# A relational graph layer with 144 sorted supers in place of 140, and signs for the fetches at more places of TensorE's stream

**Trace summary.** The page is one execution under the profiler, slowest core; times in us unless marked ns, Lnnn a source line. Parts: engine busy times, 40 slices in busy tenths (PEclk is TensorE's granted clock), DMA queues, the critical chain, the costliest instruction groups (busy, mean ns, idle before and its releaser), DMA issues.

```text
span 1062.9 us, 39145 instructions
## 1 busy us (share of the span) xinstructions
PE 1007.2 (95%) x15421; PEld 708.1 (67%) x15421; DVE 937.8 (88%) x2773; ACT 463.8 (44%) x1157; POOL 689.1 (65%) x647
## 2 busy tenths in 40 slices
PE   2998999889999999999999999999999999999996
PEld 1445677667777766777776777777777777777765
DVE  7765889999999999999999999999999999999983
ACT  3876444334444434444444444444444444444441
POOL 1230777666677776677777677777777777777720
PEclk9998999999999999999999999999999999999999
DMA  7698222222222212222222222222222222222212
GB/s 196 250 397 326 67 67 70 64 66 67 65 68 68 69 46 64 68 67 67 67 69 67 66 68 68 67 68 68 66 68 68 68 68 67 68 68 67 67 33 62
DMA packets 41738, 93.69 MB, mean 88 GB/s; under 512 B 14571, under 2 KB 14573, under 8 KB 41556
## 3 DMA queue, kind: packets, MB, share of 16 engines
q1 hardware_dynamic: 13850, 42.12, 12.0%
q0 software_dynamic: 19776, 20.29, 10.6%
q10 hardware_dynamic: 7930, 28.76, 7.0%
HBM read 63.52 MB, written 27.59 MB: 86 GB/s over the span
## 4 chain that ended last, share of the span: by engine, by line
PE 62%; DVE 22%; issue 7%; ACT 4%; DMA 3%; DVEq 1%; ACTq 1%; POOL 0%; SPq 0%; POOLq 0%
PE ps L1281 26%; PE ps L1264 19%; DVE u L946 11%; PE ps L1308 6%; ACT u L602 3%; DVE u L936 3%; PE ps L1324 2%; PE ps L1173 2%; DVE spreadv L858 2%; DMA table<-u 1%; PE ps L1197 1%; DMA w_cat<-weight 1%; DVE rank L820 1%; PE ps L1164 1%; DVE ranks L818 1%
## 5 line engine op out<-in xcount | busy, mean ns | idle before, releaser
L529 POOL DMA_INDIRECT u<-table,row_idx x583 | 629.3, 1079 | 269.2 <-issue 115.7
L672 ACT CAST u<-ps 128x384 bf16<-128x384 f32 (+1 forms) x630 | 282.8, 462 | 438.1 <-PE ps L1264 422.5
L1281 PE MATMUL ps<-u 64*64 64x512 bf16 (+1 forms) x7280 | 425.9, 375 | 0.0
L946 DVE TENSOR_SCALAR u<-iota_key,z_sb 128x512 bf16<-128x512 f16 x1190 | 366.5, 376 | 11.1 <-PE ps L1281 6.8
L1264 PE MATMUL ps<-parts,u 128*128 128x192 bf16 x3430 | 319.6, 247 | 0.5 <-ACT key_p L592 0.5
L1281 PEld LDWEIGHTS ps<-u 64*64 64x64 bf16 x7280 | 194.2, 106 | 159.9 <-issue 11.2
L1264 PEld LDWEIGHTS ps<-parts,u 128*128 128x128 bf16 x3430 | 275.5, 98 | 22.4 <-issue 21.3
L936 DVE TENSOR_SCALAR u<-u,node_id 128x1152 bf16<-128x1152 f16 (+2 forms) x420 | 183.8, 493 | 0.0
L681 ACT COPY u<-ps 128x512 f32<-128x512 f32 x140 | 75.2, 589 | 91.4 <-PE ps L1281 91.4
L966 DVE TENSOR_TENSOR accT<-accT,ps 128x32 f32 x238 | 44.5, 187 | 59.2 <-DVE accT L966 24.1
L812 DVE TENSOR_TENSOR u<-iota_slot,rank 128x896 f16<-128x896 f16 x70 | 76.4, 1092 | 2.4
(11 more groups left out here) (131 smaller groups left out, 635.7 us busy)
## 6 DMA issues: line engine op xcount, KB each, us to landing
u<-rel_dram SPq DMA_DIRECT2D x70, 544.0 KB
table<-u ACTq DMA_DIRECT2D x24, 1024.0 KB, 5.2
u<-table,row_idx POOLq DMA_INDIRECT x583
rel_dram<-rel_row SPq DMA_DIRECT2D x70, 4.2 KB
x_sb<-x SPq DMA_DIRECT2D x2, 448.0 KB
out<-h_sb SPq DMA_DIRECT2D x3, 224.0 KB
out<-h_sb ACTq DMA_DIRECT2D x3, 224.0 KB
msg_x<-table,spill_row POOLq DMA_INDIRECT x35
```

The lines of the kernel that those rows point to most:

```text
L529: pool.indirect_dma_start(out=msg_p[:, b, j, :], out_offset=None, in_=table, in_offset=bass.IndirectOffsetOnAxis(ap=row_idx[:, j, m:m + 1] ...
L672: act.copy(msg_s[:, u % MB, 0:width, :].rearrange("p q c -> p (q c)"), ps[gather_bank(u)][:, 0:width * ROW]).then_inc(s_gev, 1)
L946: dve.tensor_scalar(khot[:, v % KR, :], iota_key[:, :], z_sb[:, n % 3, 1, q:q + 1], None, ALU.is_equal).then_inc(s_khot, 1)
L1281: last = pe.matmul(ps[3 + a][half * D:(half + 1) * D, keys], msg_s[rows, u % MB, q % 2, part * D:(part + 1) * D], khot[rows, v % KR, keys] ...
```

**Starting point.**

- time, median of 3 runs: 1064.99 us (1063.71 to 1069.54)
- the profiled execution's own time: 1064.58 us
- span of its trace: 1062.9 us
- TensorE matmuls, busy: 1007.2 us (95%)
- VectorE, busy: 937.8 us (88%)
- GpSimd, busy: 689.1 us (65%)
- ScalarE, busy: 463.8 us (44%)
- mean granted clock of TensorE: 0.992

**Computes.**

```python
# N = 6250 nodes, D = 64 features, E = 200000 edges sorted by dst, R = 16 relations
h = relu(layernorm(x))                       # no scale, no shift
msg = sum over r of (h[src] * (etype == r)) @ weight[r]    # each edge: h[src] @ weight[etype]
out = x + segment_sum(msg, dst, num_segments=6250)
```

**Patch.** The sorted way takes 144 supers (72 pairs); the gathered way is left with 93 sets of 555 tiles, and the spilled fetches become 36. The planning becomes a function that is run twice: first with the sets spread evenly over the pairs, to place the fetches and the sums, and then with each pair's own sums in it, to choose the signs. Signs may now also stand at the matmuls of the sort (turn excepted), of the gathered sums, and at the third part of the sums. The allowance from a fetch to its use goes from 5.0 to 7.0 us of the plan, the least distance of two signs from 1.2 to 1.4.

```diff
-    NS, SJ, SQ, SK, SW, GR = 140, 7, 17, 3, 32, 4
+    NS, SJ, SQ, SK, SW, GR = 144, 7, 17, 3, 32, 4
...
+    def way(sums_in):
+        spots, starts, now = [], [], 0.0
+        def series(us, n):
+            spots.extend(now + us * (i + 1) for i in range(n - 1))
+            return now + us * n
+        for i, (n, c) in enumerate(STREAM):
...
+            if turned(n, c) is not None:
+                now = series(0.025, SJ) + 0.2
+            if spilled(n, c) is not None:
+                now = series(0.044, SJ)
...
+            for m, at in zip(sums_in[n], sum_at):
+                if c == at:
+                    now = series(0.06, len(tiles_of(m)))
+            if permuted(n, c) is not None:
+                now = series(0.03, SJ)
+            if ranked(n, c) is not None:
+                now = series(0.065, SJ)
+            if n >= 2 and n % 2 == 0 and c == weigh_at:
+                now = series(0.13, R)
+        return spots, starts + [now]
...
-    FIRST, LAST, LANDED, LEAST = 0.0, now - 24.0, 5.0, 1.2
+    LANDED, LEAST = 7.0, 1.4
...
+    _, starts = way([[m for m in range(NP) if m * NPR // NP == n] for n in range(NPR)])
...
+    spots, starts = way(sums_in)
+    go_spots = []
     due = 0.0
     for i in range(FETCHES):
-        at = FIRST + (LAST - FIRST) * i / FETCHES
...
+        at = (starts[-1] - 24.0) * i / FETCHES
+        if spilled_fetch[i] is not None:
+            at = max(at, starts[2 * spilled_fetch[i] + 1])
         go = min((s for s in range(len(spots)) if spots[s] >= due), key=lambda s: abs(spots[s] - at))
         due = spots[go] + LEAST
         go_spots.append(go)
...
             def sum_gathered(m):
...
+                    if j < PJ - 1:
+                        spot(last)
                 last.then_inc(s_sump, 1)
```

More of the change, by code:

```diff
@@ L143, in gnn_program @@
     ends_bank = lambda q, t: t == NT - 1 or q % 2 == 1 and t == q * SK + SK - 1
[L144 to L167, removed]
@@ L168, in gnn_program @@
-    starts.append(now)
-    FIRST, LAST, LANDED, LEAST = 0.0, now - 24.0, 5.0, 1.2
-    FETCHES = PALL + NGR
-    spilled_fetch, tile_time, go_spots = [], [], []
+    def way(sums_in):
[4 more added lines that the diff above has]
+        for i, (n, c) in enumerate(STREAM):
+            if c == 0:
+                starts.append(now)
+            now += 0.1
+            for q in ranges_of(n, c):
+                for t in range(q * SK, min(q * SK + SK, NT)):
+                    now += 0.082
+                    if not ends_bank(q, t):
+                        spots.append(now)
+            if turned(n, c) is not None:
+                now = series(0.025, SJ) + 0.2
+            if spilled(n, c) is not None:
+                now = series(0.044, SJ)
+            if i:
+                now += 0.14
+                for b in banks_of(*STREAM[i - 1]):
+                    for q in range(2 * b, min(2 * b + 2, SQ)):
+                        now += 0.214
+                        spots.append(now)
+                    if 2 * b + 1 < SQ:
+                        now += 0.214
+                        spots.append(now)
+                    else:
+                        now += 0.107
+            for m, at in zip(sums_in[n], sum_at):
[8 more added lines that the diff above has]
+        return spots, starts + [now]
@@ new lines, in gnn_program @@
+    LANDED, LEAST = 7.0, 1.4
+    FETCHES = PALL + NGR
+    _, starts = way([[m for m in range(NP) if m * NPR // NP == n] for n in range(NPR)])
+    tile_time, spilled_fetch = [], []
+    for i in range(FETCHES):
+        at = (starts[-1] - 24.0) * i / FETCHES
+        four = i - len(tile_time)
+        spills = four < NGR and starts[2 * four + 1] <= at or len(tile_time) == PALL
+        spilled_fetch.append(four if spills else None)
+        if not spills:
+            tile_time.append(at)
+    place = [min(n for n in range(NPR) if starts[n] >= tile_time[before(m) + len(tiles_of(m)) - 1] + 1.4 + LANDED or n == NPR - 1)
+             for m in range(NP)]
@@ L174, in gnn_program @@
+    sums_in = [[m for m in range(NP) if place[m] == n] for n in range(NPR)]
+    spots, starts = way(sums_in)
+    go_spots = []
     due = 0.0
     for i in range(FETCHES):
-        at = FIRST + (LAST - FIRST) * i / FETCHES
-        four = i - len(tile_time)
-        spills = four < NGR and starts[2 * four + 1] <= at or len(tile_time) == PALL
-        at = max(at, starts[2 * four + 1]) if spills else at
+        at = (starts[-1] - 24.0) * i / FETCHES
+        if spilled_fetch[i] is not None:
+            at = max(at, starts[2 * spilled_fetch[i] + 1])
@@ L183, in gnn_program @@
         go_spots.append(go)
[L184 to L191, removed]
     batch = [place[m] // 2 for m in range(NP)]
@@ L1134, in turn_excess, with spot @@
                 pe.transpose(ps[6][0:1, 0:P], excess_max[:, :], ident[:, :]).then_inc(s_excessT, 1)
+            signs, passed = set(go_spots), [None]
+            def spot(ins):
+                if passed[0] in signs:
+                    ins.then_inc(s_go, 1)
+                if passed[0] is not None:
+                    passed[0] += 1
             def turn_last(part):
@@ L1157, in sort_ranks @@
                     pe.wait_ge(s_xzev, g // 2)
-                pe.matmul(ps[6][:, 0:PT * SQ], tri[:, :], ranges[:, :, :].rearrange("p c q -> p (c q)"), start=True, stop=False)
+                spot(pe.matmul(ps[6][:, 0:PT * SQ], tri[:, :], ranges[:, :, :].rearrange("p c q -> p (c q)"), start=True, stop=False))
                 to = ps[6][:, 0:PT * SQ].rearrange("p (s j q) -> p s j q", s=2, j=SJ)
@@ L1164, in sort_ranks @@
                     last = pe.matmul(to[:, :, j + 1:, :], ones[:, :], earlier, start=False, stop=j == SJ - 2)
+                    if j < SJ - 2:
+                        spot(last)
                 last.then_inc(s_ranked, 1)
@@ L1174, in sort_permute @@
                                      start=j == 0, stop=j == SJ - 1)
+                    if j < SJ - 1:
+                        spot(last)
                 last.then_inc(s_z, 1)
@@ L1180, in rank_spilled @@
                 pe.wait_ge(s_mask, g + 1)
-                pe.matmul(ps[6][:, 448:448 + PT], tri[:, :], spill_mask[:, :], start=True, stop=False)
+                spot(pe.matmul(ps[6][:, 448:448 + PT], tri[:, :], spill_mask[:, :], start=True, stop=False))
                 to = ps[6][:, 448:448 + PT].rearrange("p (s j) -> p s j", j=SJ)
@@ L1236, in _ @@
                     sort_ranks(2)
[L1238 to L1244, removed]
             def gather(n, c):
@@ L1282, in sums @@
                                          khot[rows, v % KR, keys], start=q == 0 and part < 2, stop=(q, part) == (SQ - 1, 2))
+                        if part == 2 and half == 1 and q % 2 == 1 and a == 0:
+                            spot(last)
                     return last
@@ L1325, in sum_gathered @@
                                      hot_p[rows, m % PHOTS, j, :], start=j < tiles[0] + 2, stop=j >= PJ - 2)
+                    if j < PJ - 1:
+                        spot(last)
                 last.then_inc(s_sump, 1)
+            passed[0] = 0
             for i, (n, c) in enumerate(STREAM):
@@ L1351, in _ @@
                     turn_excess()
+            assert passed[0] == len(spots)
+            passed[0] = None
             sum_sorted(*STREAM[-1])
```

**Forecast.** The prediction took TensorE's matmul stream to bound the kernel, with VectorE close behind. It summed 1065 us + 23.3 us of added TensorE work - 3.5 us of returned idle time = 1085 us, range 1075 to 1092 us.

**Outcome.** Run time went up by 1.6%.

With 144 supers the kernel takes 1083.46 us (1079.85 to 1085.75, 8 runs); the kernel before took 1065.91 us in the runs beside it. The ratio is 1.0161, 95% interval 1.0141 to 1.018: slower by 17.5 us. The profiled execution took 1080.57 us, with a span of 1078.8 us.

The account below looks back on a forecast made before the run.

Parts of the forecast that it names:

- The price of the pairs, less that of the fetched tiles: On TensorE, two more pairs without sums add 25.4 us and 28 fewer gathered tiles save 2.1: 23.3 us more work.
- The idle time that comes back: Of TensorE's 17.8 us idle between 200 and 1000 us, fewer fetches at finer spots return 3 to 4 us.
- That the new signs cost nothing: The new signs ride on matmuls that run anyway, so they add no time.
- That the fetches slow VectorE, and so TensorE: Fetches fall from 8.8 to 8.2 per pair, letting VectorE run more freely beside GpSimd; part of the 3 to 4 us.
- the strongest way: Fetch traffic holds VectorE back; better-spread signs remove every TensorE wait, ending at 1068 us; chance of within 0.5%: 0.06.
- That GpSimd isn't a limit: GpSimd, issuing the fetches, is busy some 145 of 200 us; its fetches wait for signs and don't limit the kernel.

**Why the prediction was right, and in which of its steps.**

The main cause is the work of two more pairs on TensorE. TensorE was idle for only about 2% of the stretch in which the pairs run, so what is added to its stream is added to the time. Its busy time grew by 22.0 us (1007.2 to 1029.2), the time by 17.5 us (ratio 1.0161, 1.0141 to 1.018). With 144 supers and the old plan and signs the kernel took 1083.5 us, the same as with the new ones (1083.46); with the new plan and signs and 140 supers it took 1067.56 us beside 1065.04. So the number of supers makes the slow-down, and the signs none of it that these runs can tell.

VectorE's work grew as well, by 16.7 us (937.8 to 954.5), which is near the 17.5. That it isn't the main bound shows with 144 supers and only 93 of the 555 gathered fetches: there VectorE was busy for 932.1 us, less than before the change, and the time was still 1070.13 us, with TensorE busy for all of the 600 us from 400 to 1000.

**The price of the pairs, less that of the fetched tiles: right.** The prediction took two pairs without their gathered sums as 25.4 us and the 28 tiles that go as 2.1 us, and so 23.3 us more work on TensorE. The traces show 22.0, and 23.4 (1007.2 to 1030.6) with the old plan at both sizes, so the price stands within what two pairs of traces differ by. Of the 23.3, 0.27 us was no work but a wait for the spread values, inside the two pairs that were measured:

```profile
623.57 0.38 PE L1173 MATMUL ps<-spreadv,u 128*128 128x68 f16 x7 [0.27 <-DVE spreadv L858]
```

The trade is bad because of the two prices: a pair brings 1792 edges into the sorted way for about 12.7 us of TensorE, while a gathered set of up to 768 edges costs TensorE only about 0.45 us.

**The idle time that comes back: right in size, and one half of its reason not borne out.** It was put at 3 to 4 us of TensorE's waits and came to 4.5 us by the medians (2.8 to 7.0 us by the interval of the ratio). The reason given was fewer fetches for each pair and the finer spots of the signs. The finer spots return nothing that was measured: between 110 and 1030 us TensorE was idle for 21.1 us (140 supers, old plan), 24.1 (140, new plan), 15.3 (144, old plan) and 16.8 us (144, new plan). The idle time follows the supers, and so goes with fewer fetches and fewer gathered sums for each pair. By the times, the finer spots cost 0 to 0.4% at 140 supers; at 144 the two plans are 0.1% apart, and the intervals leave room for some 4 us either way. That the new signs cost nothing, as the prediction took it, isn't contradicted.

**That the fetches slow VectorE, and so TensorE: right, and now measured.** With 93 of the 555 gathered fetches left, and everything else in place, the kernel with 144 supers took 1070.13 us, ratio to the kernel before 1.0048 (1.0031 to 1.0066), and TensorE had no idle time at all from 400 to 1000 us. By the ratios, 1.13% of 1065 us or 12 us go with 462 fetches: 0.026 us each. At that mean price the 0.62 fetches fewer for each pair (8.83 to 8.21) in 72 pairs, 45 in all, return 1.2 us. The rest of the 4.5 us may be a higher price of the last fetches, or VectorE's smaller share of gathered one-hots and adds for a pair. VectorE's key one-hots (its instructions of 128x512, 17 for a pair) point to the first: their mean fell by 6 ns (376 to 370) with these 0.62 fetches, and by only 20 ns more (to 350) with the 6.4 that went in the kernel with few fetches. What each is worth in time wasn't separated and stays open.

This also answers the strongest way that the prediction saw to a kernel that isn't slower, by which the better spread of the fetches brings nearly all of TensorE's idle time back and the time ends at 1068 us. Even freeing VectorE of five sixths of the gathered fetches gave 1070.13 us, 0.5% over the kernel before; it doesn't pay for two pairs.

The Trainium skill, page "SBUF — State Buffer", section "Who interferes with whom", says that VectorE and GpSimd share a pair of ports, and that when a VectorE instruction in a two-port mode and a GpSimd instruction meet, the later one stands until the earlier is done. The trace agrees for the end of a fetch: each of the 190 key one-hots that take over 450 ns in the changed kernel has the end of a fetch in it, and ends 0.11 to 0.12 us after that end. It doesn't agree for the fetch as a whole: key one-hots that lie wholly inside one take 344 ns in the mean, beside 341 for those that meet none, and no key one-hot from 400 to 1000 us, the longest being 567 ns, is held up for as long as a fetch's 0.94 us of GpSimd. In which mode the one-hots run, no run here shows.

**That GpSimd isn't a limit: wrong as it was read, without effect on the sum.** The prediction read this from GpSimd's busy time, some 145 of 200 us. A fetch of 0.94 us is followed by 0.30 us of issue that isn't counted as busy, so that fetches can't come closer than about 1.25 us, and with the mean fetch of 1.08 us the 138 fetches between 800 and 1000 us before took 138 x 1.38 = 190 of 200 us. There was little room, and a kernel with 136 supers shows its end: 645 fetches in a shorter time run nearly back to back (199.6 us of GpSimd's 200 from 600 to 800 us), TensorE waits 9.1 us in all for messages that haven't come, and the granted clock falls to 0.50 in its longest wait, of 4.89 us, and stays there for some 4 us behind it. That kernel takes 1057.22 us, ratio 0.9911 (0.9876 to 0.9945): by the medians 8 us of the 22 us that two pairs fewer should free. So the better step from 140 supers was still towards fewer, by less than TensorE's price alone says.

So the change bought distance from a limit that 140 supers hadn't reached, and paid for it on the engine that had no time to give.

**What to carry to other kernels.**

Where two ways of doing the work load different engines, price the step by the engine that has no idle time, per unit of work moved, and take only the idle time that the trace shows as what can come back. How full an engine is that issues fetches isn't read from its busy time: take the distance of two fetches that follow each other without a wait, and multiply. A finer plan of when to issue is worth trying alone, at the old size, before it is credited with anything; here no return could be measured at either size.

**What was not expected of the hardware.**

The 0.30 us between back-to-back fetches of GpSimd, on top of 0.94 us of each, stands in no busy figure. In the kernel with 136 supers, one TensorE wait of 4.89 us cost more than itself: the granted clock fell from 1.00 to 0.50 while TensorE was idle, was still 0.50 in the stretch from 964 to 966 us and 0.95 in the next, and 18 matmuls took 2.99 us in place of 1.65. And the fetches slow VectorE through a minority of long instructions, those during which a fetch ends: in the changed kernel 190 of 1224 key one-hots take over 450 ns, and each ends 0.11 to 0.12 us after the end of a fetch; the mean of a key one-hot goes from 350 to 370 ns with 462 more fetches, while its median goes from 349 to 344 ns.
